# Bias and relu in one operation, statistics a pair later, and both normalisations by pairs inside the next repetition

## The diff under test

`relu(a + b1)` is written as `max(a, -b1)`, and the `b1` that is then missing is put into the bias behind `W2` (`b12` = `b2 + b1 @ W2`). GpSimd adds `Ub2` to `xs` ahead of use. The statistics of a pair are computed in the following repetition, and ScalarE normalises that pair there; the fourth pair is normalised by VectorE in the first repetition of the second layer. The second normalisation is done likewise, a pair later, with VectorE on the one tile and ScalarE on the other; only the last pair's stands behind the last repetition. The loops on VectorE and ScalarE are unrolled.

```diff
+            sp.dma_start(b1_col[:], b1.rearrange("(p o) -> p o", o=1)).then_inc(w_loaded, 16)
...
+
+            pool.wait_ge(Ub2_ready, 2)
+            pool.wait_ge(xst_ready, T * CHUNKS)
+            for c in range(CHUNKS):
+                for t in range(T):
+                    here = xs[:, t, c * CW:(c + 1) * CW].rearrange("p (c d) -> p c d", c=C)
+                    nc.gpsimd.tensor_tensor(here, here, Ub2[:, t, :].unsqueeze(1).to_broadcast([P, C, D]),
+                                            ALU.add).then_inc(biased_ready, 1)
...
-            with act.Fori(0, PAIRS) as i:
-                for s in range(2):
-                    for t in range(T):
-                        act.wait_ge(aggb_ready, 1 + (i * 2 + s) * T + t + 1)
-                        nc.scalar.activation(rls[s][:, t, :], rls[s][:, t, :], ACT.Relu).then_inc(relu_ready, 1)
+            def x1_roots(i):
+
+                act.wait_ge(x1_stats, i + 1)
+                here = slice(i * 2 * C, (i + 1) * 2 * C)
+                nc.scalar.activation(rsq[:, :, here], MV[:, :, here, 1], ACT.Sqrt,
+                                     bias=eps_col[:, 0:1]).then_inc(x1_root, 1)
+
+            for i in range(PAIRS):
+                if i > 0:
+                    x1_roots(i - 1)
                 for s in range(2):
                     for t in range(T):
                         act.wait_ge(ur_ready, (i * 2 + s) * T + t + 1)
                         nc.scalar.activation(urTs[s][:, 2 * t:2 * t + 2, :].rearrange("p c n -> p (c n)"),
                                              banks[4 * s + 2 + t][:, :], ACT.Copy).then_inc(ur_saved, 1)
-            act.wait_ge(x1_stats, 1)
-            nc.scalar.activation(rsq[:], MV[:, :, :, 1], ACT.Sqrt, bias=eps_col[:, 0:1]).then_inc(x1_root, 1)
-
-            with act.Fori(0, PAIRS) as i:
+                if i > 0:
+                    act.wait_ge(x1_shift_ready, i)
+                    for b in range((i - 1) * 2 * C, i * 2 * C):
+                        for t in range(T):
+                            here = xs[:, t, b * D:(b + 1) * D]
+                            nc.scalar.activation(here, here, ACT.Identity, bias=x1_shift[:, t, b:b + 1],
+                                                 scale=rstd[:, t, b:b + 1]).then_inc(x1_saved, 1)
+
+            def last_root(i):
+
+                act.wait_ge(x2_stats, i + 1)
+                here = slice(i * 2 * C, (i + 1) * 2 * C)
+                nc.scalar.activation(rsq[:, :, here], MV[:, :, here, 1], ACT.Sqrt,
+                                     bias=eps_col[:, 0:1]).then_inc(x2_root, 1)
+
+            def last_tile(i):
+
+                act.wait_ge(shift_ready, i + 1)
+                for b in range(i * 2 * C, (i + 1) * 2 * C):
+                    here = xs[:, 1, b * D:(b + 1) * D]
+                    nc.scalar.activation(here, here, ACT.Identity, bias=shift[:, b:b + 1],
+                                         scale=rstd[:, 1, b:b + 1]).then_inc(out1_ready, 1)
+
...
-                    if s == 0:
-                        act.wait_ge(x1c_ready, (i + 1) * 2 * T * C)
+                    if s == 0 and i < PAIRS - 1:
+                        act.wait_ge(x1_saved, (i + 1) * 2 * T * C)
+                    elif s == 0:
+                        act.wait_ge(x1c_ready, 2 * T * C)
...
+                if i > 0:
+                    last_root(i - 1)
+                else:
+                    x1_roots(PAIRS - 1)
...
+                if i > 0:
+                    last_tile(i - 1)
...
-            act.wait_ge(x2_stats, 1)
-            nc.scalar.activation(rsq[:], MV[:, :, :, 1], ACT.Sqrt, bias=eps_col[:, 0:1]).then_inc(x2_root, 1)
-            act.wait_ge(x2_stats, 3)
-            with act.Fori(0, CHUNKS) as c:
-                for b in range(C):
-                    here = xs[:, 1, bass.ds(c * CW + b * D, D)]
-                    nc.scalar.activation(here, here, ACT.Identity, bias=shift[:, bass.ds(c * C + b, 1)],
-                                         scale=rstd[:, 1, bass.ds(c * C + b, 1)]).then_inc(out1_ready, 1)
+            last_root(PAIRS - 1)
+            last_tile(PAIRS - 1)
...
+            pe.wait_ge(w_loaded, 16 * W_LOADS)
+            nc.tensor.matmul(banks[7][:, 0:D], b1_col[:].to_broadcast([P, P]), W2s[:], start=True,
+                             stop=True).then_inc(b1W2_ready, 1)
...
-                    pe.wait_ge(relu_ready, (i * 2 + s + 1) * T)
+                    pe.wait_ge(aggb_ready, 1 + (i * 2 + s + 1) * T)
...
+            pe.wait_ge(y_used, 1 + PAIRS * 2 * T)
...
+            dve.wait_ge(w_loaded, 16 * W_LOADS)
+            net.post(V.tensor_scalar(minus_b1[:], b1_bc[:], -1.0, None, ALU.mult))
+            dve.wait_ge(b1W2_ready, 1)
+            net.post(V.tensor_tensor(b12[:], b2_bc[:], banks[7][:, 0:D], ALU.add))
             dve.wait_ge(U_saved, 2)
-            dve.wait_ge(w_loaded, 16 * W_LOADS)
+            net(V.tensor_reduce(rsumU[:], U[:], AX_X, ALU.add))
             for t in range(T):
-                net(V.tensor_reduce(rsumU[:, t:t + 1], U[:, t, :], AX_X, ALU.add))
-                net(V.tensor_scalar(Ub2[:, t, :], b2_bc[:], rsumU[:, t:t + 1], None, ALU.mult))
+                V.tensor_scalar(Ub2[:, t, :], b12[:], rsumU[:, t:t + 1], None, ALU.mult).then_inc(Ub2_ready, 1)
+
+            def bias_and_relu(i):
+
+                for s in range(2):
+                    for t in range(T):
+                        dve.wait_ge(agg_ready, (i * 2 + s) * T + t + 1)
+                        V.tensor_tensor(rls[s][:, t, :].rearrange("p (c d) -> p c d", c=C),
+                                        banks[4 * s + t][:, :].rearrange("p (c d) -> p c d", c=C),
+                                        minus_b1[:].unsqueeze(1).to_broadcast([P, C, D]), ALU.max).then_inc(aggb_ready, 1)
+
+            bias_and_relu(0)
+            for t in range(T):
...
-            with dve.Fori(0, PAIRS) as i:
+            def pair_stats(i):
+
+                for s in range(2):
+                    stats(net, i * 2 + s, xw1[s])
+                V.tensor_copy(sm[:, i:i + 1], sm[:, 4:5]).then_inc(x1_stats, 1)
+
+            def x1_inverse(i):
+
+                here = slice(i * 2 * C, (i + 1) * 2 * C)
+                dve.wait_ge(x1_root, i + 1)
+                net(V.reciprocal(rstd[:, :, here], rsq[:, :, here]))
+                V.scalar_tensor_tensor(out=x1_shift[:, :, here], in0=MV[:, :, here, 0], scalar=-1.0,
+                                       in1=rstd[:, :, here], op0=ALU.mult, op1=ALU.mult).then_inc(x1_shift_ready, 1)
+
+            for i in range(PAIRS):
+                if i > 0:
+                    bias_and_relu(i)
+                    pair_stats(i - 1)
+                    x1_inverse(i - 1)
                 for s in range(2):
                     for t in range(T):
-                        dve.wait_ge(agg_ready, (i * 2 + s) * T + t + 1)
-                        V.tensor_tensor(rls[s][:, t, :].rearrange("p (c d) -> p c d", c=C),
-                                        banks[4 * s + t][:, :].rearrange("p (c d) -> p c d", c=C),
-                                        over_batches(b1_bc[:]), ALU.add).then_inc(aggb_ready, 1)
-                for s in range(2):
-                    net = Chain(dve, net_link, before + (i * 2 + s) * (T + STATS))
-                    for t in range(T):
                         dve.wait_ge(y_ready, (i * 2 + s) * T + t + 1)
-                        here = xs[:, t, bass.ds(i * (2 * CW) + s * CW, CW)]
+                        dve.wait_ge(biased_ready, (i * 2 + s) * T + t + 1)
+                        here = xs[:, t, bass.ds((i * 2 + s) * CW, CW)]
                         V.tensor_tensor(xw1[s][:, t, :], here, banks[4 * s + 2 + t][:, :], ALU.add).then_inc(y_used, 1)
-                        dve.wait_ge(y_used, 1 + (i * 2 + s) * T + t + 1)
-                        here = xw1[s][:, t, :].rearrange("p (c d) -> p c d", c=C)
-                        net(V.tensor_tensor(here, here, over_batches(Ub2[:, t, :]), ALU.add))
-                    stats(net, i * 2 + s, xw1[s])
-            V.tensor_copy(sm[:, 0:1], sm[:, 1:2]).then_inc(x1_stats, 1)
-            dve.wait_ge(x1_root, 1)
+                dve.wait_ge(y_used, 1 + (i + 1) * 2 * T)
+            pair_stats(PAIRS - 1)
             fin = Chain(dve, fin_link)
-            fin(V.reciprocal(rstd[:], rsq[:]))
...
-            with dve.Fori(0, CHUNKS) as c:
-                for t in range(T):
-                    for b in range(C):
-                        here = xs[:, t, bass.ds(c * CW + b * D, D)]
-                        V.tensor_scalar(here, here, MV[:, t, bass.ds(c * C + b, 1), 0],
-                                        rstd[:, t, bass.ds(c * C + b, 1)], ALU.subtract,
-                                        ALU.mult).then_inc(x1c_ready, 1)
-
-            dve.wait_ge(x1c_ready, T * B)
-            with dve.Fori(0, PAIRS) as i:
+
+            def last_inverse(i):
+
+                here = slice(i * 2 * C, (i + 1) * 2 * C)
+                dve.wait_ge(x2_root, i + 1)
```

(56 more changed lines are left out.)

## The computation

```python
def L0(x, A, W1, b1, W2, b2):                # spectral layer
    L_norm = ...                             # normalised Laplacian of A
    _, U = jnp.linalg.eigh(L_norm)
    agg = jnp.einsum('mn,bnd->bmd', U.T, x)
    h = jax.nn.relu(agg @ W1 + b1)
    return jnp.einsum('nm,bmd->bnd', U, h @ W2 + b2)

def L1(x, adj, Wg0, bg0, Wg1, bg1, Wih, Whh, bih, bhh):
    h = jax.nn.relu(jnp.einsum('ts,bsh->bth', adj, x @ Wg0 + bg0))
    h = jax.nn.relu(jnp.einsum('ts,bsh->bth', adj, h @ Wg1 + bg1))
    for p in range(1, 5):                    # one LSTM for each window length p
        wins = windows of p rows of h
        h = h with each window's last row set to the LSTM's last state
    return h

x = layernorm(x + L0(x, adj, ...))           # (x - mean) / sqrt(var + 1e-5)
x = layernorm(x + L1(x, adj, ...))
```

## Where the time went without the edit

| | before |
|---|---|
| time, median of 3 runs | 2012.62 us (2011.33 to 2013.33) |
| the profiled execution: its time | 2014.71 us |
| the profiled execution: its span | 2013.0 us |
| TensorE (PE) busy | 1382.6 us, 69% |
| VectorE (DVE) busy | 1537.4 us, 76% |
| ScalarE (ACT) busy | 745.0 us, 37% |
| GpSimd (POOL) busy | 193.2 us, 10% |

### One profiled run, no edit

How to read it: one execution, slowest core, us unless ns; L and a number is a source line. 1 busy time by engine, 2 the same in 40 slices (tenths; PEclk the granted TensorE clock), 3 DMA queues, 4 the chain that set the end, 5 groups by cost and what they waited for, 6 DMA issues and landing times.

```text
span 2013.0 us, 27163 instructions
## 1 busy us (share of the span) xinstructions
PE 1382.6 (69%) x5344; PEld 1073.0 (53%) x5344; DVE 1537.4 (76%) x9536; ACT 745.0 (37%) x2122; POOL 193.2 (10%) x855
## 2 busy tenths in 40 slices
PE   4777877877877767767772234215576899999994
PEld 3666666666666656666661033104354566675753
DVE  5887887887887888888788999999755655555555
ACT  2333333333333333333332233225111466556565
POOL 2111111111111111111112000000000000000000
PEclk7555555555555555555555565658788999999997
DMA  5000000000000000000000000000000000000003
GB/s 140 1 1 1 1 1 1 1 1 1 1 1 1 1 1 1 1 1 1 1 1 1 0 0 1 0 0 1 0 0 0 0 1 0 0 0 0 0 0 83
DMA packets 13209, 12.60 MB, mean 6 GB/s; under 512 B 624, under 2 KB 10000, under 8 KB 13072
## 3 DMA queue, kind: packets, MB, share of 16 engines
q1 hardware_dynamic: 13072, 11.23, 2.0%
HBM read 7.03 MB, written 4.19 MB: 6 GB/s over the span
## 4 chain that ended last, share of the span: by engine, by line
DVE 55%; PE 35%; issue 6%; ACT 3%; DVEq 1%; POOL 0%; ACTq 0%; POOLq 0%
PE bank L1054 14%; PE bank L848 8%; DVE rowD L1421 4%; DVE wk L1258 3%; PE bank L807 3%; DVE AE L1287 3%; PE bank L1064 3%; DVE sc L1277 2%; DVE q L1435 2%; DVE xst L1215 2%; DVE sc L1184 2%; DVE sc L1241 2%; DVE sc L1304 2%; PE bank L1037 2%; DVE H_row L1189 2%
## 5 line engine op out<-in xcount | busy, mean ns | idle before, releaser
L807 PE MATMUL bank<-ident,AE 128*128 128x128 f32 x383 | 148.4, 457 | 209.6 <-DVE AE L1287 200.7
L858 PE MATMUL bank<-AE,yc 128*128 128x2 f32 x764 | 203.7, 359 | 29.5 <-DVE yc L1215 13.4
L602 ACT ACTIVATE v_raw<-I_tile,AE,NB 128x1 f32<-128x1 f32 x382 | 133.7, 381 | 237.4 <-DVE NB L1191 237.4
L858 PEld LDWEIGHTS bank<-AE,yc 128*128 128x128 f32 x764 | 181.8, 318 | 64.1 <-DVE yc L1215 44.0
L848 PEld LDWEIGHTS bank<-AE 128*128 128x128 f32 x764 | 182.6, 320 | 58.9 <-DVE AE L1325 58.9
L595 ACT ACTIVATE sc<-sc 128x1 f32<-128x1 f32 x254 | 51.5, 203 | 432.1 <-DVE sc L1241 432.1
L848 PE MATMUL bank<-AE 128*128 128x2 f32 (+31 forms) x764 | 198.9, 382 | 8.6
L807 PEld LDWEIGHTS bank<-ident,AE 128*128 128x128 f32 x383 | 60.2, 198 | 231.2 <-DVE AE L1287 222.2
L941 PE MATMUL bank<-dx,pair_bf 128*128 128x448 bf16 (+1 forms) x54 | 26.8, 497 | 218.7 <-DVE dx L1387 218.7
L1201 DVE CUSTOM_DVE_ANT_0 xst<-AE,bank 128x256 f32<-128x256 f32 (+7 forms) x382 | 115.0, 326 | 55.5 <-PE bank L807 52.1
L862 PE MATMUL bank<-yc,I_tile 128*128 128x1 f32 x508 | 146.2, 357 | 12.6
(11 more groups left out here) (493 smaller groups left out, 3239.7 us busy)
## 6 DMA issues: line engine op xcount, KB each, us to landing
out_dram<-xs SPq DMA_DIRECT2D x16, 256.0 KB, 3.2
adj_sb<-in_adj_dram SPq DMA_DIRECT2D x1, 256.0 KB, 2.9
b_bc<-in_L_gnn_b_dram SPq DMA_DIRECT2D x2, 64.0 KB, 2.8
W1s<-in_L_gnn_W_dram SPq DMA_DIRECT2D x1, 64.0 KB, 2.4
W2s<-in_L_gnn_W_dram SPq DMA_DIRECT2D x1, 64.0 KB, 2.5
Wg0s<-in_L_gnn_Wg_dram SPq DMA_DIRECT2D x1, 64.0 KB, 2.3
Wg1s<-in_L_gnn_Wg_dram SPq DMA_DIRECT2D x1, 64.0 KB, 2.1
bg_bc<-in_L_gnn_bg_dram SPq DMA_DIRECT2D x1, 64.0 KB, 3.6
```

Source lines behind the costliest of these rows:

```text
L602: ins = nc.scalar.activation(v_raw[odd][:, t:t + 1], I_[:, t, lead:lead + 1], ACT.Identity, bias=AE[:, t, here_a(j):here_a(j) + 1], scale=nb)
L807: ins = nc.tensor.transpose(banks[j % 2][:, t * P:(t + 1) * P], AE[:, t, here_a(j):here_a(j) + 1].to_broadcast([P, P]), ident[:])
L858: ins = nc.tensor.matmul(banks[odd][:, N:N + 2], yc[odd][:, 0, t:t + 1].to_broadcast([P, P]), AE[:, t, place:place + 2], start=(t == t0), ...
```

## A guess before measuring

It took the spectral layer to be bound by a serial chain of VectorE's work and TensorE's products. From 2012.6 us, 44 (second layer sooner) and 9.3 (end) came off, 4 (roots, gates) was added: about 1963 us, range 1947 to 1981.

## Timing with the edit

New time over old: 0.974, so faster.

| | before | after |
|---|---|---|
| time, median | 2011.97 us (2010.71 to 2013.33) | 1959.43 us (1958.85 to 1960.72) |
| ratio to before | 1 | 0.974, 95% interval 0.9729 to 0.9752 |
| the profiled execution: time; span | 2014.71 us; 2013.0 us | 1959.1 us; 1957.4 us |
| PE busy | 1382.6 us | 1373.9 us |
| DVE busy | 1537.4 us | 1516.6 us |

The account below looks back on a forecast made before the run.

Parts of the forecast that it names:

- the second layer's start: Second layer's next products, which started at 1580.06, were to start near 1536, without the normalisation sweep ahead: 44 us sooner.
- A later repetition of the spectral layer: Each spectral-layer repetition after the first was estimated at 17.5 us, where two biases lay 25.4 us apart before.
- products and biases about 4: First term of a later spectral-layer repetition: TensorE's products and the bias additions, about 4 us.
- Statistics were put at 8.7 us: Second term of a later spectral-layer repetition: VectorE's statistics, estimated at 8.7 us after the four remaining additions are taken off.
- Root, copies, products and additions: Third term of a later spectral-layer repetition: square root, ScalarE's copies, second products and additions, about 5 us.
- GpSimd takes over four additions of 0.70 us: Spectral layer: of 14.3 us of VectorE's work per repetition, four additions of 0.70 us go to GpSimd.
- about 8.7 us of statistics move under the next repetition's products: Spectral layer: about 8.7 us of VectorE's statistics move under the next repetition's 8.68 us of products.
- The serial wait that the prediction named: Spectral layer: ScalarE's root for the previous pair precedes this pair's copies, so copies and second products still wait for statistics.
- The end was to be 9.3 us shorter: At the end ScalarE normalises 8 slices in place of 32, three quarters of 12.4 us: 9.3 us less.
- The 4 us charged for roots and delayed gates: Second layer's repetitions: added normalisations mostly fit beside TensorE's products; 4 us in all added for square roots and delayed gates.
- The way in which the time was to end slower: GpSimd's additions and ScalarE's function changes delay all eight repetitions some 8 us each, about 2023 us; slower had chance 0.03.

## Afterwards

### Why the prediction was right, and where its terms were off

**The main cause of the 52.5 us.** In the spectral layer and on the way into the second layer TensorE stands idle far less for VectorE and ScalarE, and works at a higher clock; that is the largest part, 27.3 us. Written as loops unrolled first, then the rest, the runs give: 12.3 us from the loops on VectorE and ScalarE, unrolled in the kernel before with nothing else changed (2011.04 to 1998.74 us). Then 27.3 us in the stretch from the first products with U to the second products with adj, which took 120.8 us with the loops unrolled and 93.5 us with the whole change. Then 11.5 us at the end, where a kernel with the whole change, but the second normalisation as one sweep, needed 28.0 us from its last additions and the changed kernel 16.6 us. The first is a difference of medians, the others are read from profiled executions, so their sum, 51.1 us, can't be expected to meet 52.5 us more closely.

**What makes the stretch shorter.** What TensorE waited for in it (us in total, times, longest): first in the kernel before with its loops unrolled, then in the changed kernel, then in the changed kernel with the old order (the statistics in their own repetition, and one sweep on VectorE between the layers):

```profile
PE bank L1064 <- ACT xst L725: 16.2, 1, 16.2
PE bank L1037 <- ACT rl L710: 14.2, 3, 4.7
...
PE bank L1093 <- ACT urT L737: 5.2, 3, 1.7
PE bank L1112 <- ACT xst L770: 4.3, 1, 4.3
...
PE bank L1101 <- ACT xst L761: 13.4, 1, 13.4
PE bank L1074 <- DVE rl L1796: 5.2, 3, 2.7
```

The whole stretch with the loops unrolled and in the changed kernel: length, then busy us (and instructions) of PE, PEld, DVE, ACT and POOL, the granted clock as a share of full speed, and the DMA.

```profile
1449.25:1570.05 120.80, 90.37 (x385) 66.98 (x386) 79.69 (x280) 24.23 (x41) 0.00 (x0) 0.86 0.00 0
...
1447.69:1541.22 93.53, 84.05 (x385) 62.55 (x386) 55.41 (x207) 32.21 (x76) 19.71 (x16) 0.96 0.00 0
```

So the 27.3 us are three pieces. The three waits inside the repetitions fell from 14.2 to 5.2 us, 9.0 us less. The wait between the layers fell from 16.2 to 4.3 us, 11.9 us less. And the same number of recorded matmuls (385) kept TensorE busy for 6.3 us less, at a higher clock: with the loops unrolled the products with UT behind the three waits of 4.7 us took 9.76, 9.24 and 8.86 us at a mean granted clock of 0.73, 0.77 and 0.81, between the two levels of 1.2 and 2.4 GHz; in the changed kernel, where no wait inside the repetitions is longer than 1.7 us, they ran at 1.00 and these products took 7.1 us.

Two parts of the change shorten the waits inside the repetitions, and either is enough. With the new order and the old work (a relu of its own, four more additions on VectorE) these waits were 5.2 us and the stretch 93.4 us; with the new work and the old order they were 5.2 us too, and the stretch 104.0 us. The gains of the two, 27.4 and 16.8 us against 120.8 us, don't add up: at full clock TensorE is then busy for about 17.6 us of a repetition of 18.9 to 19.3 us, so little is left to gain. Between the layers only the order helps: that wait was 13.4 us with the old order and 4.3 us with the new one. There it is the normalisation by pairs that counts and not the place of the statistics: with the statistics alone moved back into their own repetition the wait was 4.3 us as well, and the stretch 94.7 us.

**The predicted time, 1963 us, held (1959.43 us), with terms that were off in both directions.** That it came within 4 us is in part luck. The sum has no term for the unrolled loops, which alone gave 12.3 us; and what the second layer's start fell short by (38.9 us sooner in place of 44) was made good by the end (12.6 us in place of 9.3) and by the second layer (4.2 us shorter in place of 4 us longer). The mechanism that it named, VectorE's work between TensorE's products, is the one that the runs show, but what each part of the change is worth it had wrong.

- A later repetition of the spectral layer was put at 17.5 us (its three terms add up to 17.7) and took 19.33 us. The term that was mis-sized is "products and biases about 4": the products with U alone take 6.88 us, and the last bias 0.69 us. Statistics were put at 8.7 us and took 6.6 us: the 8.7 us were the rest of 14.3 us (14.58 by the starts of the rows) behind eight additions, and with its loops unrolled the kernel before took 12.25 us for this piece, of which the eight additions leave about 6.5. Root, copies, products and additions were put at about 5 us and took 5.2 us (1479.46 to 1484.63).
- That GpSimd takes over four additions of 0.70 us was counted on VectorE's path. With the new order it is worth nothing: with these additions and the relu back the ratio was 0.9741 against 0.974, because VectorE waits 4.1 us per repetition for the products with U.
- That about 8.7 us of statistics move under the next repetition's products was counted as a gain in itself. With only the statistics moved back the time was 1961.23 us, a ratio of 0.9743 against 0.974: in their old place they lie beside the products with U, which take just as long (6.6 and 6.88 us).
- The serial wait that the prediction named, root before copies before second products, is there: ScalarE's root at 1479.46, its copies, then TensorE at 1480.80. It costs TensorE 1.72 us of idle time, and VectorE's statistics set when it ends.
- The second layer's next products, the second ones with adj, were to start 44 us sooner. They started 38.9 us sooner (1580.06 to 1541.21), of which 2.1 us lie ahead of the change's stretch. Besides the repetitions (the last addition was put near 1520 and ended at 1524.03), the products with adj that were put at 7.2 us took 10.03 us: TensorE had stood idle for 4.3 us while ScalarE normalised the third pair, and the granted clock was then 0.50, that is 1.2 GHz, and 1.00 again from 1534.0 on.
- The end was to be 9.3 us shorter. ScalarE's part was right (12.4 to 3.18 us); with 1.8 us of stores and 1.3 us from the unrolled loops it came to 12.6 us in the profiled executions.
- The 4 us charged for roots and delayed gates in the second layer had the wrong sign. From its second products with adj to its last additions that layer became 4.2 us shorter (403.80 to 399.63 us), and the second normalisations in it cost nothing (399.66 us without them). The gain is that of the loops: the kernel before with its loops unrolled has 399.76 us.

The way in which the time was to end slower, with GpSimd and ScalarE holding up every repetition by some 8 us to about 2023 us (eight times 8 us on top of 1963 us would be 2027), did not come about: GpSimd's sixteen additions took 19.7 us and were done at 1468.59, in the first two repetitions, no engine waited for them, and the wait behind ScalarE's root costs TensorE 1.72 us per repetition.

### What to carry to other kernels

When two parts of a change relieve the same engine, undo each alone and also ask what the loop would be bound by once one of them is in: here either sufficed inside the repetitions, and only what stood between the stages (a sweep, the last statistics) was a gain of its own. Before crediting work that moves off an engine, look in the timeline for idle time of that engine in the same repetition. When a change also unrolls loops, run the kernel before with its loops unrolled: here that was 12.3 of 52.5 us. When TensorE's waits shrink, look at its granted clock as well, since the same products became 6.3 us shorter here. A normalisation over all data between two layers or at the end is worth taking apart by pieces when the next stage leaves an engine idle.

### What the runs showed of the hardware that was not expected

Loops written with registers cost time of ScalarE's tables as well. The compiled loop held a table load of ScalarE ahead of a plain copy in every repetition, four of 1.28 us, where the same lines unrolled had none there. The Trainium skill, "ScalarE activation tables: per-element evaluation and per-set limits", section "Table sets in the compiler and the runtime", says that the back end places the table loads per block. These traces fit that: nine loads from 1440 us on with the loops, two with the loops unrolled.

In the changed kernel the square root brings a load of its own in each later repetition of the second layer. Timeline of ScalarE there:

```profile
1640.53 0.60 ACT L775 ACTIVATE G<-bank 128x512 f32<-128x512 f32 x1 [1.13 <-PE bank L1112]
1641.14 1.28 ACT L751 ACT_TABLE_LOAD   x1
1642.44 0.31 ACT L751 ACTIVATE rsq<-MV,eps_col 128x16 f32<-128x16 f32 x1
1645.89 0.60 ACT L784 ACTIVATE G<-bank 128x512 f32<-128x512 f32 x1 [3.14 <-PE bank L1112]
```

It falls into time in which ScalarE waits for TensorE (3.14 us are left over behind the root), so it is free. The Trainium skill, "ScalarE: Activation LUTs", section "What ACT_TABLE_LOAD costs", gives 1283 ns for the load, which the trace agrees with (1283 ns), and some 1380 ns of drain with it. Of a drain these rows show nothing: the copy ends at 1641.13, the load begins at 1641.14, ends at 1642.42, and the root begins at 1642.44.

VectorE was slower while GpSimd worked. In the changed kernel with the old order GpSimd's additions ran until 1469.67; in that time VectorE's scaling of a 128x512 tile (L1815) took 1.49 us at 1467.06, and 0.42 us at 1472.73 and later. With the statistics alone moved back the pair of these operations took 1.46 us in place of 0.76 us. In the changed kernel they run after GpSimd is done. That GpSimd is the cause is not shown by a run of its own.
